# Symmetric products of the cross-mixing stage stored by ring distance

## The edit

The 36 products of 8 channels, before in rows of a triangle (i from 0 to 7, j from i on), are stored by distance d around a ring of 8: for d = 0 to 3 eight products of i and i + d modulo 8, and for d = 4 the four that are left. To make the ring a plain run of addresses, the transposed context and the transposed normalised x get 11 places per channel group, with the first 3 repeated behind the 8; ScalarE writes these with copies of their own. The pair products of a quarter are then 2 instructions, and a gating 4 (parts 0 and 1 where there were three parts). The values of one output channel lie 8 words apart, so the reduction reads them with that stride. Channel groups go outermost in the layouts. `y` shares memory with the transposed normalised x, with waits to match. Behind the last group, all four tiles are summed by VectorE.

```diff
     CH = ssm.shape[0]
     CI = P // CH
     TRI = CI * (CI + 1) // 2
-    OFF = [i * CI - i * (i - 1) // 2 for i in range(CI)]
+    RING = CI // 2
+    EXT = CI + RING - 1
...
-    MIX_EARLY = {5: [("gate", 0, 0), ("gate", 0, 1)], 6: [("mix", 0, 0)], 7: [("mix", 0, 1)], 8: [("gate", 2, 2)],
+    MIX_EARLY = {5: [("gate", 0, 0)], 6: [("mix", 0, 0)], 7: [("mix", 0, 1)], 8: [("gate", 2, 1)],
                  9: [("mix", 2, 1)], 10: [("mix", 3, 1)]}
-    MIX_LATE = {5: [("gate", 0, 2)], 6: [("mix", 1, 0), ("mix", 1, 1)], 7: [("gate", 2, 0), ("gate", 2, 1)],
+    MIX_LATE = {5: [("gate", 0, 1)], 6: [("mix", 1, 0), ("mix", 1, 1)], 7: [("gate", 2, 0)],
                 8: [("mix", 2, 0)], 9: [("mix", 3, 0)]}
-    GATE_POOL = {6: [(1, 0), (1, 1)], 7: [(1, 2)], 8: [(3, 0)], 9: [(3, 1), (3, 2)]}
+    GATE_POOL = {6: [(1, 0), (1, 1)], 8: [(3, 0)], 9: [(3, 1)]}
...
-        ctx_T = sb("ctx_T", [KC, CH, NB, CI])
-        kv_mem = sb("kv_mem", [2 * KC * QH * NB * TRI])
-        kv = kv_mem[:, :].rearrange("p (r c h b t) -> p r c h b t", r=2, c=KC, h=QH, b=NB)
-        conv = sb("conv", [KC, CH, NB, TRI])
+        ctx_T = sb("ctx_T", [CH, KC, NB, EXT])
+        kv_mem = sb("kv_mem", [2 * QH * KC * NB * TRI])
+        kv = kv_mem[:, :].rearrange("p (r h c b t) -> p r h c b t", r=2, h=QH, c=KC, b=NB)
+        conv = sb("conv", [CH, KC, NB, TRI])
...
         def as_gated(flat):
-            return flat.rearrange("p (n j i) -> p n j i", j=CI, i=CI)
+            return flat.rearrange("p (n e) -> p n e", e=CI * CI)
         gated0 = as_gated(kv_mem[:, 0:KC * CH * CI * CI])
-        gated1 = sb("gated1", [KC * CH, CI, CI])
+        gated1_mem = sb("gated1", [KC * CH * CI * CI])
+        gated1 = as_gated(gated1_mem[:, :])
...
-        ln2_T = sb("ln2_T", [KC, CH, NB, CI])
+        y_mem = sb("y_mem", [CH * KC * NB * EXT])
+        ln2_T = y_mem[:, :].rearrange("p (h c b e) -> p h c b e", h=CH, c=KC, b=NB)
+        y = y_mem[:, 0:NB * DM].rearrange("p (b n) -> p b n", b=NB)
...
+        def strided(base, at, dims):
+
+            return bass.AP(base.tensor, base.offset + at, [list(base.ap[0]), list(base.ap[1])] + dims)
+
         def gate_part(eng, kind, b, part):
 
-            pc = conv[:, :, :, b].rearrange("p c h t -> p (c h) t")
-            qc = ln2_T[:, :, :, b].rearrange("p c h i -> p (c h) i")
+            n = KC * CH
+            pair = conv[:, :, :, b].rearrange("p h c t -> p (h c) t")
+            q = ln2_T[:, :, :, b].rearrange("p h c e -> p (h c) e")
             o = GATED[kind][b]
-            if part < 2:
-                for i in (range(3), range(3, CI))[part]:
-                    last = eng.tensor_tensor(o[:, :, i:CI, i], pc[:, :, OFF[i]:OFF[i] + CI - i],
-                                             qc[:, :, i:i + 1].to_broadcast([P, KC * CH, CI - i]), ALU.mult)
-            else:
-                for j in range(CI - 1):
-                    last = eng.tensor_tensor(o[:, :, j, j + 1:CI], pc[:, :, OFF[j] + 1:OFF[j] + CI - j],
-                                             qc[:, :, j + 1:CI], ALU.mult)
-            return last
+            half = RING * CI
+            ring = [[CI, RING], [1, CI]]
+            if part == 0:
+                return eng.tensor_tensor(strided(o, 0, ring), strided(pair, 0, ring),
+                                         strided(q, 0, [[1, RING], [1, CI]]), ALU.mult)
+            eng.tensor_tensor(strided(o, half + 1, [[CI + 1, RING - 1], [1, CI]]),
+                              strided(pair, CI, [[CI, RING - 1], [1, CI]]),
+                              strided(q, 0, [[0, RING - 1], [1, CI]]), ALU.mult)
+            eng.tensor_tensor(strided(o, half, [[CI + 1, RING]]), pair[:, :, half:TRI], q[:, :, RING:CI], ALU.mult)
+            return eng.tensor_tensor(o[:, :, 2 * half - RING:2 * half], pair[:, :, half:TRI], q[:, :, 0:RING],
+                                     ALU.mult)
...
-                for i in range(CI):
-                    k_i = ctx_T[:, :, q * QH:(q + 1) * QH, :, i:i + 1].rearrange("p c h b i -> p c (h b) i")
-                    k_j = ctx_T[:, :, q * QH:(q + 1) * QH, :, i:CI].rearrange("p c h b i -> p c (h b) i")
-                    o = kv[:, q % 2, :, :, :, OFF[i]:OFF[i] + CI - i].rearrange("p c h b t -> p c (h b) t")
-                    last = nc.gpsimd.tensor_tensor(o, k_i.to_broadcast([P, KC, QH * NB, CI - i]), k_j, ALU.mult)
-                last.then_inc(kv_ready, 1)
+                k = ctx_T[:, q * QH:(q + 1) * QH].rearrange("p h c b e -> p (h c b) e")
+                o = kv[:, q % 2].rearrange("p h c b t -> p (h c b) t")
+                nc.gpsimd.tensor_tensor(strided(o, 0, [[CI, RING], [1, CI]]), strided(k, 0, [[0, RING], [1, CI]]),
+                                        strided(k, 0, [[1, RING], [1, CI]]), ALU.mult)
+                nc.gpsimd.tensor_tensor(o[:, :, RING * CI:TRI], k[:, :, 0:RING], k[:, :, RING:CI],
+                                        ALU.mult).then_inc(kv_ready, 1)
...
-                if part == 2:
+                if part == 1:
                     last.then_inc(gated_ready[1], 1)
 
             def add_bias(kind, g, s):
 
                 if s == 0:
                     pool.wait_ge(y_free, 32 * (g - 1) + 16)
+                    if kind == "after":
+                        pool.wait_ge(gated_ready[0], 2 * g)
+                        pool.wait_ge(gated_ready[1], 2 * g)
...
                 if what == "ctx":
                     after(act, kv_ready, 4 * g)
-                    o, i = ctx_T[:, n].rearrange("p h b i -> p b h i"), b_h_i
+                    act.wait_ge(x_written, bank_turn(kind, g, (what, n)))
+                    ctx_n = ctx_T[:, :, n].rearrange("p h b e -> p b h e")
+                    nc.scalar.activation(ctx_n[:, :, :, CI:EXT], b_h_i[:, :, :, 0:EXT - CI], ACT.Copy)
+                    o, i = ctx_n[:, :, :, 0:CI], b_h_i
                             act.wait_ge(ready, 2 * g)
-                    o = conv[:, :, n].rearrange("p c b t -> p c (b t)")
-                    i = bank_x[:, 0:KC * NB * TRI].rearrange("p (c n) -> p c n", c=KC)
+                    o = conv[:, n].rearrange("p c b t -> p (c b t)")
+                    i = bank_x[:, 0:KC * NB * TRI]
                 elif what == "lin_w":
                     o, i = lin_hi[:, :, :].rearrange("p c n -> p (c n)"), bank_x[:, :]
                 elif what == "ln2":
-                    half = ln2_T[:, :, :, 2 * n:2 * n + 2].rearrange("p c h b i -> p c b h i")
+                    half = ln2_T[:, :, :, 2 * n:2 * n + 2].rearrange("p h c b e -> p c b h e")
                     half_bank = bank_x[:, :].rearrange("p (c b h i) -> p c b h i", c=KC, b=2, h=CH)
+                    if n == 0:
+                        act.wait_ge(y_free, 32 * (g - 1) + 16)
                     act.wait_ge(x_written, bank_turn(kind, g, (what, n)))
-                    nc.scalar.activation(half[:, 0], half_bank[:, 0], ACT.Copy)
-                    o, i = half[:, 1], half_bank[:, 1]
+                    nc.scalar.activation(half[:, 0, :, :, 0:CI], half_bank[:, 0], ACT.Copy)
+                    for c in range(KC):
+                        nc.scalar.activation(half[:, c, :, :, CI:EXT], half_bank[:, c, :, :, 0:EXT - CI], ACT.Copy)
+                    o, i = half[:, 1, :, :, 0:CI], half_bank[:, 1]
                 elif what == "ln3":
...
             def mix(kind, g, b, c):
 
                 dve.wait_ge(gated_ready[b % 2], 2 * (g - 1) + b // 2 + 1)
+                gated = GATED[kind][b].rearrange("p (h c) (r j) -> p c h j r", c=KC, j=CI)
                 nc.vector.tensor_reduce(out=ln[:, b, c * P:(c + 1) * P].rearrange("p (h j) -> p h j", h=CH),
-                                        in_=GATED[kind][b][:, c * CH:(c + 1) * CH], op=ALU.add,
-                                        axis=AX.X).then_inc(mix_ready, 1)
+                                        in_=gated[:, c], op=ALU.add, axis=AX.X).then_inc(mix_ready, 1)
...
-                for piece in [("gate", 0, 0), ("gate", 0, 1), ("gate", 0, 2), ("mix", 0, 0), ("mix", 0, 1),
-                              ("gate", 2, 0), ("gate", 2, 1), ("gate", 2, 2), ("mix", 2, 0), ("mix", 2, 1)]:
+                for piece in [("gate", 0, 0), ("gate", 0, 1), ("mix", 0, 0), ("mix", 0, 1), ("gate", 2, 0),
+                              ("gate", 2, 1), ("mix", 1, 0), ("mix", 1, 1)]:
                     mixing_piece("after", g, piece)
                 read_bank("after", g, (10, 0))
                 x3_moments("after", g, 0)
+                for piece in [("mix", 2, 0), ("mix", 2, 1), ("mix", 3, 0), ("mix", 3, 1)]:
+                    mixing_piece("after", g, piece)
                 ln_normalise(2, g - 1, x2, 0)
                 read_bank("after", g, (10, 1))
                 x3_moments("after", g, 1)
...
-            def back_and_sum(g, s):
-
-
-                pe.wait_ge(mix_ready, 8 * (g - 1) + 2 * (s + 1))
-                back_to_tokens([2 * s])
-                pe.wait_ge(gated_ready[1], 2 * (g - 1) + s + 1)
```

(25 more changed lines are left out.)

## What the kernel has to compute

```
x = x + attn(layernorm(x))                 # 16 heads of 128, x is 16 x 128 x 256, f32
x = x + xattn(ctx, ctx, layernorm(x))      # below
x = x + ffn(layernorm(x))                  # weight binarised to sign * mean |w|, bias

def xattn(k, v, q):                        # H channel groups of 8 channels
    kv  = einsum('bhil,bhjl->bijhl', k, v)           # k and v are the same tensor: symmetric in i, j
    y   = causal convolution of kv along l with ssm_kernel[h]
    out = y + kv * D[h]
    return einsum('bijhl,bhil->bjhl', out, q)        # gate with q_i, sum over i
```

## Where the time went without the edit

| what | value |
|---|---|
| time, median of 3 runs | 621.0 us (620.88 to 622.24) |
| span of the profiled execution | 620.2 us |
| TensorE busy | 558.5 us (90%) |
| VectorE busy | 432.9 us (70%) |
| ScalarE busy | 318.8 us (51%) |
| GpSimd busy | 328.6 us (53%) |
| chain that ended last, by engine | PE 59%, DVE 28%, ACT 7%, issue 4% |
| of it, gating on VectorE (L231 and L235) | 5% and 4% |
| reduction `mix` on VectorE (L629), 28 of them | 1209 and 1207 ns each |
| pair products on GpSimd (L364), 128 instructions | 61.1 us, 512 ns each |
| granted TensorE clock from 0 to 573 us, by stretch | 0.96 to 1.00 |
| the same from 573 to 621 us | 0.69 |

### One profiled run, no edit

How to read it: one execution, slowest core, us unless ns; L and a number is a source line. 1 busy time by engine, 2 the same in 40 slices (tenths; PEclk the granted TensorE clock), 3 DMA queues, 4 the chain that set the end, 5 groups by cost and what they waited for, 6 DMA issues and landing times.

```text
span 620.2 us, 10103 instructions
## 1 busy us (share of the span) xinstructions
PE 558.5 (90%) x3272; PEld 490.6 (79%) x3272; DVE 432.9 (70%) x789; ACT 318.8 (51%) x954; POOL 328.6 (53%) x420
## 2 busy tenths in 40 slices
PE   3999999999969799999987799999996889998294
PEld 2788889998858688898877689898886778887194
DVE  5476564665788876666789985666689986645974
ACT  3567665565555456456544465655644356554100
POOL 4433675534475487453466685653456864802841
PEclk9999999999998999999998999999997989999677
DMA  8485321012102010032102100140111100100000
GB/s 261 148 231 186 103 69 34 1 53 69 43 26 60 26 35 20 17 119 61 38 19 67 34 17 18 33 118 21 33 35 34 32 20 18 53 34 1 0 1 34
DMA packets 50501, 34.47 MB, mean 56 GB/s; under 512 B 2816, under 2 KB 50336, under 8 KB 50336
## 3 DMA queue, kind: packets, MB, share of 16 engines
q1 hardware_dynamic: 50464, 34.00, 18.3%
HBM read 31.87 MB, written 4.22 MB: 58 GB/s over the span
## 4 chain that ended last, share of the span: by engine, by line
PE 59%; DVE 28%; ACT 7%; issue 4%; POOL 1%; DMA 0%; DVEq 0%; ACTq 0%
PE bank_s L856 7%; DVE kv_mem L231 5%; PE bank_o L809 4%; DVE kv_mem L235 4%; PE bank_o L811 4%; PE bank_o L810 4%; DVE vals_lo L613 3%; PE bank_v L809 3%; PE bank_v L810 3%; PE bank_q L809 3%; PE bank_v L811 3%; PE bank_q L811 3%; PE bank_q L810 3%; PE bank_k L811 3%; PE bank_k L809 3%
## 5 line engine op out<-in xcount | busy, mean ns | idle before, releaser
L457 ACT ACTIVATE probs<-bank_s,neg_max 128x128 f32<-128x128 f32 x256 | 90.6, 367 | 131.8 <-DVE neg_max L585 131.8
L339 POOL TENSOR_TENSOR w_hi<-w_raw,zero 128x512 fp32r<-128x512 f32 x64 | 73.5, 1148 | 97.2 <-PE bank_k L811 97.2
L809 PE MATMUL bank_o<-wo_hi,vals_hi 128*128 128x256 f32 x256 | 76.8, 300 | 25.1 <-DVE vals_lo L613 25.1
L342 POOL TENSOR_TENSOR w_lo<-w_raw,w_hi 128x512 fp32r<-128x512 f32 x64 | 94.9, 1483 | 5.0
L601 DVE TENSOR_TENSOR probs_lo<-probs,probs_hi 128x512 fp32r<-128x512 f32 x64 | 60.3, 942 | 40.8 <-ACT probs_hi L465 40.4
L364 POOL TENSOR_TENSOR kv_mem<-ctx_T 128x256 f32<-128x256 f32 (+7 forms) x128 | 61.1, 512 | 52.2 <-PE bank_x L930 28.0
L585 DVE TENSOR_REDUCE neg_max<-bank_s 128x4 f32<-128x512 f32 x64 | 44.0, 688 | 55.3 <-PE bank_s L856 55.1
L613 DVE TENSOR_TENSOR vals_lo<-v_sb,vals_hi 128x512 fp32r<-128x512 f32 x64 | 48.9, 764 | 40.7 <-ACT vals_hi L475 40.7
L809 PEld LDWEIGHTS bank_o<-wo_hi,vals_hi 128*128 128x128 f32 x256 | 50.2, 196 | 31.3 <-DVE vals_lo L613 30.1
L811 PE MATMUL bank_o<-wo_hi,vals_lo 128*128 128x256 f32 x256 | 74.0, 289 | 0.0
L810 PE MATMUL bank_o<-wo_lo,vals_hi 128*128 128x256 f32 x256 | 73.8, 288 | 0.0
(11 more groups left out here) (110 smaller groups left out, 1444.8 us busy)
## 6 DMA issues: line engine op xcount, KB each, us to landing
w_raw<-in_L_attn_w_qkv SPq DMA_DIRECT2D x128, 128.0 KB, 2.3
inputs<-in_x SPq DMA_DIRECT2D x8, 256.0 KB, 3.4
gated<-in_L_attn_w_qkv SPq DMA_DIRECT2D x8, 256.0 KB, 3.6
gated<-in_L_attn_w_o SPq DMA_DIRECT2D x8, 256.0 KB, 4.2
inputs<-in_ctx SPq DMA_DIRECT2D x4, 512.0 KB, 3.6
x<-in_x SPq DMA_DIRECT2D x4, 512.0 KB, 4.5
toeplitz_rows<-padded_kernel SPq DMA_DIRECT2D x1, 2048.0 KB, 12.7
toeplitz<-toeplitz_rows SPq DMA_DIRECT2D x1, 2048.0 KB, 8.0
```

The source lines that it names most:

```text
L339: nc.gpsimd.tensor_tensor(hi, raw, zero[:, :].to_broadcast([P, 2 * KC * HD]), ALU.add).then_inc(w_hi_ready, 1)
L342: nc.gpsimd.tensor_tensor(lo, raw, hi.bitcast(F32), ALU.subtract).then_inc(w_ready, 1)
L457: last = nc.scalar.activation(probs[:, b], bank_s[:, b * SEQ:(b + 1) * SEQ], ACT.Exp, bias=neg_max[:, h % 2, b:b + 1], accum_out=row_sum[: ...
L809: nc.tensor.matmul(out_, a_hi, b_hi, start=start, stop=False)
```

## On the chip

The edit cost 5.1% of the run time.

The changed kernel takes 653.1 us (652.1 to 654.5) against 621.5 us on the same chip: a ratio of 1.051, with a 95% interval of 1.049 to 1.053. Its profiled execution has a span of 651.1 us.

The account below looks back on a forecast made before the run. The prediction took VectorE to set the pace where the change acts. From 621 us it took 20 for the heads and 9 for the tail, added 2 for copies: 594 us, range 578 to 609.

Parts of the forecast that it names:

- A gating loses about 5 us, since small instructions cost mostly their fixed part.: VectorE gating: 2048 products need 3.1 us at a plain product's rate, against about 9.05 us on average before.
- Four more reductions of 1.2 us.: Tail: four added reductions, 1.2 us each, take the place of the 32 summing matmuls, 7.6 us.
- GpSimd's pair products get shorter but seldom end the chain.: Pair products on GpSimd: shorter after the change, but given no term of their own in the sum.
- The heads give 20 us, by what TensorE lets through.: Three groups with heads running: six gatings give 30 to 36 us of VectorE, about two thirds reaching the time: 20 us.
- 6.5 to 7.5: Heads: us that TensorE alone would need for an iteration without convolutions, at about 0.73 us per convolution.
- The tail gives 9 us.: Tail: two gatings save 4 to 5 us each, summing matmuls go, four reductions come, GpSimd must finish: net 9 us.
- The strongest way to slower: Strided reductions double to 2.4 us and gating with overlapping operands runs no faster: 632 us; slower given chance 0.08.
- 2 us of copies: Added small ScalarE copies, about 24 of 0.3 us, some ahead of convolutions: 2 us back.

## Afterwards

### Why the prediction was wrong

The forecast was 594 us, faster; the kernel got slower, from 621.5 to 653.1 us. The main cause is double. The reduction behind the gating now reads words 8 apart, and takes 2.1 us instead of 1.2, 32 times: with its reads put on neighbouring words alone, the changed kernel took 633.3 us, 19.8 less. And GpSimd's few long instructions hold VectorE up: with these cut into pieces of 256 elements alone, the kernel took 629.3 us, 23.9 less. With both it took 603.3 us, 18.5 us below the kernel before on the same chip (621.8). So the change brings some 18 us and pays 50. The kernels with neighbouring reads add other values than the reference asks for: they measure the cost. With GpSimd cut alone, which keeps the reference's values, the kernel is still 1.3% slower than before.

*A gating loses about 5 us, since small instructions cost mostly their fixed part.* Near in size, and the reason holds only in part: a gating on VectorE went from 9.05 to 5.0 us, a gain of 4.1. There is a fixed part: in the kernel before, with GpSimd idle, a gating instruction took 0.21 us for 32 elements and 0.28 us for 128. But beside GpSimd's own gating, as in four of the eight records of each, the same two sizes took 0.40 and 0.65 us, and ended 0.07 and 0.15 us after the GpSimd instruction that had been running. These are instructions of the second half of a gating in the tail of the kernel before, first beside GpSimd's gating, then with GpSimd idle:

```profile
L235 DVE TENSOR_TENSOR kv_mem<-conv,ln_T 128x128 f32<-128x128 f32 x1 | 0.6, 640 | 0.0
L235 DVE TENSOR_TENSOR kv_mem<-conv,ln_T 128x32 f32<-128x32 f32 x1 | 0.4, 402 | 0.0
...
L235 DVE TENSOR_TENSOR kv_mem<-conv,ln_T 128x128 f32<-128x128 f32 x1 | 0.3, 278 | 0.0
L235 DVE TENSOR_TENSOR kv_mem<-conv,ln_T 128x32 f32<-128x32 f32 x1 | 0.2, 214 | 0.0
```

So a good part of the 9.05 us was waiting for GpSimd, the very thing that the forecast then left out. The large instruction of 1024 elements in the changed kernel takes 1.20 us at best, but 1.87 in the mean and 2.95 at worst, because it meets GpSimd too.

*Four more reductions of 1.2 us.* This is the first step that failed: the forecast kept the reduction at 1.2 us. It cost most in the tail, and it failed in the heads as well, where the sum left the 24 reductions out as unchanged. The change turns the layout: the gating writes runs of eight neighbours, and the reduction, which before read eight neighbours, now reads each of its words in another run. One side of the pair was costed, the other taken over. The reduction goes from 1.18 ns to 2.0 ns an element, and 32.6 us of gating saved became 33.1 us of reductions added. That the stride alone does this was shown on the kernel before: with only its reductions turned to a stride of 8 words it went to 639.4 us, 17.5 us more. The Trainium skill, in Vector Engine (DVE) Microarchitecture Reference, section Measured stream behaviour on trn2, says that a stream runs at its full rate only in runs of at least two adjacent words that start on an 8-byte boundary, and gives 1.71 to 2.51 ns an element for two-operand streams where one or both sources, or the destination, hop at every word. The reduction here has one operand, and its rise is of that kind: 1.18 ns an element in runs, 2.0 ns at a step of 8 words.

*GpSimd's pair products get shorter but seldom end the chain.* True as a sum, and the wrong question; this is the second step that failed, since the sum has no term for what a GpSimd instruction does to VectorE beside it. A quarter's products fell from 4.1 us in eight instructions to 2.7 us in two, but one of the two takes 2.0 us, and a gating instruction on GpSimd 2.6 us, where the longest of before took 0.9 in the mean. While one runs, the division of the probabilities, the low parts and the normalisation on VectorE stand still: a division that began 0.56 us into such an instruction took 2.62 us in place of 0.69 and ended 0.55 us after it. These lie on the path from scores to probabilities of every head, so such a meeting can delay TensorE: by the profile TensorE stood idle for 49.3 us in the heads, where it was 29.9 before, and 33.1 with GpSimd's instructions cut alone. Not all of the standing still is beside the long instructions themselves; more divisions than before also met GpSimd's splitting of the weights (ten instead of six, and six again with the cut). The reduction, which has one operand in SBUF, is not held up: it stays within 1.97 to 2.19 us in all 32 cases, with GpSimd running beside it or idle. The Trainium skill, in SBUF — State Buffer, section Who interferes with whom, describes an exclusive lock, held for the whole instruction, between GpSimd and those VectorE operations that have two inputs in SBUF or run in a mode that uses two ports, and none with a reduction. The trace agrees, with these numbers.

*The heads give 20 us, by what TensorE lets through.* The changed kernel lost 27.8 us there instead. The estimate of what TensorE lets through was somewhat high: with both costs taken away the heads gain 13.6 us, from 416.8 to 403.2. (Its working is a little off as well, the other way: 9.1 us less four convolutions of 0.73 us leave 6.2 us for TensorE alone, not 6.5 to 7.5.) What turned the gain into a loss is what it assumed about VectorE.

*The tail gives 9 us.* It lost 3.8. The two gatings on the chain gained 4.4 us instead of 8 to 10 (14.0 us before, 9.6 after), because the first of them runs beside GpSimd's and takes 6.6 us. The other term, the summing matmuls against four reductions, came to nothing: 7.63 us against 7.57. The four reductions ahead of them cost another 3.0 us more than before. Most of the rest of the loss is work that now stands on the chain around the last reductions, about 3 us more than before (transposing the sums back in two halves, the sum into x, the statistics), and a feed-forward that takes 1.4 us longer. With both costs taken away the tail takes 43.9 us, 4.3 below before, half of the forecast.

*The strongest way to slower.* It named the stride, with a reduction doubled to 2.4 us, and gave 632 us for it, but only if the gating ran no faster. That sum does not come out of its terms: 24 reductions in the heads at 1.2 us more, two thirds of it let through, are 19 us, the tail is some 7 us longer (eight reductions of 2.4 us in place of four of 1.2 us and the matmuls), and with 2 us of copies this is about 649 us. The gating did run faster, and a reduction still took 0.9 us more of the 1.2 named. The second cost, GpSimd's long instructions, it did not name at all.

What stays open: how the 23.9 us divide between GpSimd's gating and its pair products, which were cut together; why the two edits bring 6 us more together than the sum of each; and how much of the 18 us comes from the gating alone.

### What to carry to other kernels

A change of layout has a writer and a reader: cost the instruction that reads the new order as well as those that write it, and multiply by how often each runs. Merging many small instructions on an engine that shares something with another makes each turn longer for the one that waits; look in the timeline at which short operations on the critical path run beside it, and judge by the longest single instruction, not by the sum. Where the median of an untouched group stays and its mean and maximum rise, something holds it up from outside.

### What the runs showed of the hardware that was not expected

A GpSimd instruction that runs holds up a division on VectorE to its end, and the record of the division counts the wait as busy: 2.62 us for work of 0.69 us. All 17 divisions of the changed kernel that took over 0.75 us ended 0.55 us after the GpSimd instruction beside which they began. A normalisation with a single tensor operand is held up as well: its longest instruction took 2.03 us in the changed kernel, ending 0.15 us after a GpSimd pair product of 1.92 us, and 1.37 us with GpSimd's instructions cut.

GpSimd's four pieces of 256 elements beside VectorE took 3.96 us where one of 1024 took 2.63, so cutting costs GpSimd half as much again there, and the kernel still gained 23.9 us.

The granted TensorE clock in the tail fell from 0.70 in the mean to 0.56, so most of the changed kernel's tail ran at the lower of its two levels, 1.2 of 2.4 GHz. The 32 summing matmuls are gone from it: TensorE was busy 27.3 us of the tail before, and 14.7 of it after. Four transposes of normalised tokens took 1.13 us instead of 0.67 there; four such stand twice on the chain, about 1 us in all.
